# Attention on TensorE: each slot's part for the keys' side ahead of its part for the maxima's side

**Profile.** One profiled execution on the slowest core, in us unless ns is written; L12 is line 12 of the kernel. 1 busy time (PEld: TensorE's weight loads), 2 busy tenths in 40 slices (PEclk: granted clock), 3 DMA queues, 4 the chain that ended last, 5 costly groups with the idle time before them and its releaser, 6 DMA issues.

```text
span 1982.6 us, 44359 instructions
## 1 busy us (share of the span) xinstructions
PE 1618.1 (82%) x13288; PEld 1218.0 (61%) x13288; DVE 1334.3 (67%) x3549; ACT 1122.8 (57%) x2795; POOL 1058.0 (53%) x1722
## 2 busy tenths in 40 slices
PE   3354599999845999999999999998998729999995
PEld 3354588888833555555555555555554428889894
DVE  5755388878724666777776777776767336878784
ACT  2332267766532756666666666666665505666663
POOL 4766276776742434455544455543453344767675
PEclk9999999999966999999999999999999859999997
DMA  5232212122119755775655764556661121122120
GB/s 190 75 109 73 62 50 59 55 61 58 49 46 146 108 98 92 111 122 98 107 104 96 122 119 102 107 100 101 111 109 33 55 68 37 59 60 58 58 61 22
DMA packets 146496, 166.12 MB, mean 84 GB/s; under 512 B 16310, under 2 KB 136668, under 8 KB 146270
## 3 DMA queue, kind: packets, MB, share of 16 engines
q1 hardware_dynamic: 132046, 126.75, 33.3%
q0 software_dynamic: 13440, 35.72, 5.9%
q10 hardware_dynamic: 784, 0.81, 0.1%
HBM read 100.75 MB, written 63.25 MB: 83 GB/s over the span
## 4 chain that ended last, share of the span: by engine, by line
PE 45%; issue 12%; ACT 11%; DVE 10%; DMA 10%; POOL 9%; SPq 1%; POOLq 0%; DVEq 0%; ACTq 0%
PE bank L1384 10%; PE bank L1544 8%; DMA out_dram<-space,qsa 7%; PE bank L1528 6%; PE bank L1508 5%; PE bank L1572 5%; ACT space L907 4%; ACT space L849 4%; POOL rs L707 3%; DVE bm L1283 3%; PE bank L1391 3%; PE bank L1376 2%; PE bank L1510 2%; ACT space L870 1%; POOL out_dram L717 1%
## 5 line engine op out<-in xcount | busy, mean ns | idle before, releaser
L1283 DVE TENSOR_REDUCE bm<-bank 128x4 f32<-128x512 f32 x640 | 435.2, 687 | 245.5 <-PE bank L1510 241.7
L907 ACT ACTIVATE space<-bank 128x512 f32<-128x512 f32 x640 | 370.1, 595 | 312.6 <-PE bank L1544 199.4
L743 POOL TENSOR_SCALAR_AFFINE_SELECT space<-space 128x256 f32<-128x256 f32 x512 | 199.7, 408 | 446.6 <-ACT space L907 445.9
L1508 PE MATMUL bank<-ks,qsa 96*128 96x512 bf16 (+3 forms) x1024 | 278.6, 311 | 46.0 <-DVE bm L1283 28.6
L1528 PE MATMUL bank<-qsa,ks 99*128 99x512 bf16 (+3 forms) x1024 | 249.8, 306 | 58.4 <-ACT space L907 50.5
L849 ACT ACTIVATE space<-bank 128x256 bf16<-128x256 f32 x560 | 206.0, 378 | 91.7 <-PE bank L1457 82.6
L1384 PE MATMUL bank<-w_h,xtO_l 128*128 x1120 | 249.8, 307 | 8.3 <-DVE xtO_l L1264 8.3
L1508 PEld LDWEIGHTS bank<-ks,qsa 96*128 96x128 bf16 x1024 | 101.1, 99 | 200.4 <-DVE bm L1283 119.8
L1384 PEld LDWEIGHTS bank<-w_h,xtO_l 128*128 128x128 f32 x1120 | 200.7, 198 | 10.3 <-issue 10.2
L1510 PE MATMUL bank<-mask_q,identb 128*128 128x128 bf16 x1024 | 196.8, 224 | 0.0
L1544 PE MATMUL bank<-space,va 128*17 128x512 f32 (+3 forms) x2048 | 182.7, 453 | 1.4 <-POOL space L743 1.3
(11 more groups left out here) (252 smaller groups left out, 4404.0 us busy)
## 6 DMA issues: line engine op xcount, KB each, us to landing
scratch<-chunks SPq DMA_DIRECT2D x64, 384.0 KB, 2.5
qsa<-scratch SPq DMA_DIRECT2D x192, 128.0 KB, 4.5
ks<-scratch SPq DMA_DIRECT2D x192, 128.0 KB, 7.7
qsa<-sorted SPq DMA_DIRECT2D x140, 132.0 KB, 2.1
x<-out_dram SPq DMA_DIRECT2D x16, 512.0 KB, 5.0
res<-out_dram SPq DMA_DIRECT2D x16, 512.0 KB, 10.3
x<-in_L_attn_x_dram SPq DMA_DIRECT2D x6, 512.0 KB, 4.3
res<-in_L_attn_x_dram SPq DMA_DIRECT2D x5, 512.0 KB, 4.0
```

Of the source, the lines that this page charges most:

```text
L743: ins = eng.affine_select(out=v, in_=v, compare_op=ALU.is_ge, fill=0.0, base=0, pattern=[[0, 2], [1, P]], channel_multiplier=-1)
L907: eng.activation(dst, v, ACT.Exp, scale=SCALE).then_inc(sem["exp_ready"], 1)
L1283: eng.tensor_reduce(dst, src, AX.X, ALU.max).then_inc(sem["block_maxima"], 1)
L1508: eng.matmul(v[:, o:o + w_], qs[i % 2][0:KR, h, t * P:(t + 1) * P], ks[i % 2][0:KR, h, 0:w_], start=True, stop=False)
```

**Timings so far.**

- time, median of 3 runs: 1980.12 us (1970.88 to 1986.14)
- the profiled execution, time / span: 1984.36 us / 1982.6 us
- PE busy: 1618.1 us (82%)
- VectorE (DVE) busy: 1334.3 us (67%)
- ScalarE (ACT) busy: 1122.8 us (57%)
- GpSimd (POOL) busy: 1058.0 us (53%)
- chain that ended last, by engine: PE 45%, issue 12%, ACT 11%, DVE 10%, DMA 10%, POOL 9%

**Task.**

```python
x = x + 0.5 * ffn(layernorm(x))          # 4 experts, the top 2 of each token
x = x + attention(layernorm(x))
x = x + 0.5 * ffn(layernorm(x))

def attention(x):                        # x: 16 sequences, 512 tokens, 256 wide
    q, k, v = x @ Wq, *split(x @ Wkv)    # 16 heads of 16
    dots = einsum('bhid,bhjd->bhij', q * scale, k)
    dots = where(causal, dots, MASK_VAL)
    attn = softmax(dots)
    return einsum('bhij,bhjd->bihd', attn, v) @ Wo
```

**Change tried.** In every slot TensorE issues the part for the keys' side first and the part for the maxima's side after it. Nothing else is changed: the same instructions, the same waits, the same banks, the same order on the other engines.

```diff
@@ -1608,8 +1608,8 @@
                 for p in range(NSTEP):
                     s = pieces(i, p)
                     for j in range(NPART):
+                        keys_part(i, p, j)
                         maxima_part(i, p, j)
-                        keys_part(i, p, j)
                         pv(i, p, j)
                         for w in s[j]:
                             piece(w)
```

**Outcome.** The kernel now needs 2.4% more time.

With the keys' part first the kernel takes 2026.22 us, median of 3 runs (2020.12 to 2033.87), against 1980.12 us before: a ratio of 1.0241, 95% interval 1.0156 to 1.0326, 46 us slower. The profiled execution took 2020.12 us with a span of 2018.3 us.

A forecast was written before the change was run, and what follows sets the result against it. The prediction took TensorE as what ends last in the attention stage, its idle time set by waits for ScalarE and VectorE. It summed 1980 + 57 - 8 = 2029 us, range 1996 to 2050.

The forecast's parts named there:

- 0.45 us are lost at each of 126 waits, 57 us: Slots 2 and 3 of 63 steps: the maxima's 0.45 us no longer fill the exponential's gap, 57 us over 126 waits.
- VectorE catches up and 8 of its 27.5 us are taken back: Maxima's side waits for VectorE, 27.5 us: longer steps let VectorE catch up, saving 8 us.
- In an unbroken run of slots the swap should cost nothing: Unbroken slots: both sides have the same work between two of their own parts, so the swap costs nothing.
- The other side, that earlier keys' parts give the other engines a lead: ScalarE and VectorE gain a lead, later waits vanish, most of 27.5 us goes: 1960 us; chance of faster 0.06.

**Why the prediction was right in its direction and main cause, and where its steps missed.**

**The main cause.** The kernel is slower because TensorE takes its matmuls in program order, and the swap puts a keys' part that must wait for an exponential ahead of a maxima's part that could run. The exponential cannot start before a values part has read the columns that it overwrites. Before, TensorE filled that gap with the maxima's part; after, it stands idle and issues the maxima's part behind the keys' part. The waits of the keys' matmuls for the exponential rose from 50.5 to 102.6 us, in nearly the same number (143 and 145), with idle times of 0.40 and 0.34 us before and 0.78 us after. Swapping only the two slots in which this happens (a slot is a fifth of a step; they are 2 of every 10) gave 2015.13 us, 35 of the 46 us; swapping all others gave 1996.14 us. With the values part moved to the front of its slot, so that keys and maxima both stand between it and the keys' part that depends on it, the wait fell to 7.5 us and the kernel took 1935.92 us with the keys first everywhere.

**"0.45 us are lost at each of 126 waits, 57 us": the place was right, the size was not.** The count is a little high: the last 6 of the 126 lie where no maxima's part is left to issue, and they are as long before as after; 120 remain. The 0.45 us is too much. Between the end of a values part and the keys' part lie 0.78 us before and after alike, as the exponential sets them. What grew is the distance from the keys' part to the next values part, since the maxima's part now runs there. The rows of the second of the two slots, before:

```profile
1114.10 0.22 PE L1510 MATMUL bank<-mask_q,identb 128*128 128x128 bf16 x1
1114.16 0.22 PE L1508 MATMUL bank<-ks,qsa 96*128 96x128 bf16 x1
...
1114.78 0.39 PE L1528 MATMUL bank<-qsa,ks 99*128 99x384 bf16 x2 [0.34 <-ACT space L907]
1115.10 0.63 PE L1544 MATMUL bank<-space,va 128*17 128x256 f32 x8
```

and after:

```profile
1120.78 0.39 PE L1528 MATMUL bank<-qsa,ks 99*128 99x384 bf16 x2 [0.78 <-ACT space L907]
...
1121.44 0.63 PE L1544 MATMUL bank<-space,va 128*17 128x256 f32 x8
```

From keys to values it is 0.32 us before and 0.66 after; in the first slot 0.32 (1112.62 to 1112.94) and 0.60 (1118.34 to 1118.94). The loss is 0.28 and 0.34 us, and 60 x (0.28 + 0.34) = 37 us, against the 35 measured with these slots alone swapped. The 0.45 took the maxima's part to the end of its last record, the mask's matmul of 0.22 us, but the next matmul can start 0.06 us after such a one, as at 1114.16. For the same reason the rise of the idle time, 102.6 - 50.5 = 52.1 us, overstates the cost: some of what stands as idle after stood as busy before, and TensorE's busy time fell by 14.6 us with the same instructions.

With these slots alone swapped, steps 0, 2 and 4 of a sequence's eight became longer by 0.61 to 0.62 us, as these distances have it. Step 6 grew by only 0.28 us where the clock stayed full (8.67 to 8.95), as two short delays of TensorE shrank by 0.18 us each, before the transposes of the mixture's input and before the next step; and step 3, which has no such wait, grew by 0.52 (6.46 to 6.98), where the waits of a projection piece for VectorE rose from 1.8 to 5.1 us in all.

**"VectorE catches up and 8 of its 27.5 us are taken back": this did not happen.** The maxima's waits for VectorE are 28.9 us after. They lie in steps 5 and 6, where VectorE has other work, and the longer steps elsewhere did not shorten them. Something else was taken back: the keys' waits for a DMA transfer fell to 1.4 us, from this line before:

```profile
PE bank L1528 <- DMA qsa<-nmt: 7.0, 4, 2.9
```

**"In an unbroken run of slots the swap should cost nothing": this step failed.** Swapping all slots but the two cost 16 us, and with the gap filled the two orders still differ by 17 us (1935.92 and 1918.67). The step looked only at the distance between two parts of the same side. It left out what stands directly ahead of the pieces at the end of a slot: a matmul of 512 or 256 columns of the keys' part before, the mask's 128 columns after. The distance between two projection pieces rose from 1.21 to 1.26 and from 1.28 to 1.33 us where the keys' part ends wide, and stayed at 1.33 where it ends with 128 columns. Keys first in the wide slots alone cost 21 us (some of it perhaps by a lower granted clock: at the same 0.953 it is 1995.97 against 1975.50 to 1984.15 us), in the narrow ones nothing (1978.97 against 1979.7 us). The projection pieces account for some 8 of the 16 us, by an estimate of 153 slots at 0.05 us, and two waits of pieces for banks that VectorE frees for 5. That a weight load shows behind a short matmul fits the distances, but no run changed the load by itself, and slots that end with transposes, whose loads are shorter (0.14 against 0.19 us), grew by at most 0.01 us.

**The sum.** 57 - 8 = 49 us were forecast and 46 measured. That they are so close is luck, as the terms offset one another: the two slots gave 35 instead of 57, VectorE gave nothing back, and 16 came from slots that were thought to be free.

**The other side, that earlier keys' parts give the other engines a lead, did not pay.** ScalarE's waits for keys' parts did fall, from 112.9 to 94.4 us, but those for values parts rose from 199.4 to 225.6, as these parts came later, and VectorE's for the maxima's scores from 216.0 to 257.7.

**What to carry to other kernels.**

Where an engine takes its work in program order, look for the waits that stand inside a step and for the work that now fills them: the independent work belongs between a producer and the consumer that waits for it, and moving the producer ahead of both (here the values part, 44 us with one order and 62 with the other) can be worth more than choosing between the two. To price such a swap, take the distance between the starts of two matmuls and not the end of a record: here that gives 0.28 and 0.34 us, where the end of a record gave 0.45. What stands directly ahead of a matmul with float weights can matter too: here projection pieces came 0.05 us later behind 128 columns than behind 512 or 256. A count of waits and one uncovered gap, read from the timeline, gave the direction and the main cause.

**What the runs showed of the hardware that was not expected.**

In the projection pieces a weight load of 128 x 128 floats (0.19 us) behind a matmul of 128 columns, which holds the array 0.06 us, cost about 0.05 us more than behind one of 512 columns (0.23 us). The load does not hold back the matmul by its whole uncovered time, 0.13 us, but by less than half of it; a transpose's load of 0.14 us there cost at most 0.01 us.

A record of a matmul is longer than the time for which it keeps the next one away: the mask's matmul of 128 columns is recorded with 0.22 us, and the next starts 0.06 us after it. So idle time counted from the end of a record is not the time lost: in the two slots a wait's idle time rose by 0.38 and 0.44 us, and the length by 0.28 and 0.34.
